# Loads with two buffers or queues of their own, and a rounding step moved to one engine, in an 8-core state-space and ternary-FFN layer

## The edit

Four things. In the projection tiles the loads of the next tile wait for the previous tile's last evicted product instead of its stores, and they use semaphores of their own (`xp0`, `xp1`, `sz0`, `sz1`). Both passes over a weight matrix alternate between two halves of the load buffer. The groups 1, 4 and 7 of the hidden values are rounded like the others.

```diff
     for ti in range(9):
-        dep = ph5 + x2t[-1:]
+        dep = ph5 + y4e_prev[-1:]
         lxp = [P.dma(w1f[:, mo * 256:mo * 256 + wn],
                      capd(s_xp2, mo * 128 * TLOC + c0, [[TLOC, 128], [1, wn]]),
-                     after=dep) for mo in range(KD)]
+                     after=dep, tag=f"xp{mo % 2}") for mo in range(KD)]
         lsz = [P.dma(sb_st2.ap()[:, mo * 256:mo * 256 + wn],
                      capd(s_sz, mo * 128 * TLOC + c0, [[TLOC, 128], [1, wn]]),
-                     after=dep) for mo in range(KD)]
+                     after=dep, tag=f"sz{mo % 2}") for mo in range(KD)]
...
-                     after=[lxp[mo]] + gate[-2:])
+                     after=[lxp[mo]] + gate[-2:] + (wi4_prev if mo < 2 else []))
...
-        bi = bcast_read(sb_abc.ap()[:, 0:wn], R_I1, c0, wn, after=[crI] + dep)
-        bm = bcast_read(sb_bbc.ap()[:, 0:wn], R_MI, c0, wn, after=[crM] + dep)
+        bi = bcast_read(sb_abc.ap()[:, 0:wn], R_I1, c0, wn,
+                        after=[crI] + dep + a3_prev)
+        bm = bcast_read(sb_bbc.ap()[:, 0:wn], R_MI, c0, wn,
+                        after=[crM] + dep + a3_prev)
...
-                      ps[mo % 4].ap()[:, 0:wn], ALU.add, ALU.add, after=mms + ut)
+                      ps[mo % 4].ap()[:, 0:wn], ALU.add, ALU.add,
+                      after=mms + ut + (x2sp_prev if mo == 0 else []))
...
     def quant_weight(d_w, NOUT, NIN, vc_s, vc_si, after):
+        par_last = [list(after), list(after)]
         for r in range(kout):
-            lw = P.dma(xhf[:, 0:NIN], capd(d_w, r * 128 * NIN, [[NIN, 128], [1, NIN]]),
-                       after=list(after) + acc[-1:])
-            ab = act(xlf[:, 0:NIN], xhf[:, 0:NIN], AF.Abs, after=[lw] + acc[-1:])
+            pq_ = r % 2
+            lw = P.dma(xhf[:, pq_ * NIN:pq_ * NIN + NIN],
+                       capd(d_w, r * 128 * NIN, [[NIN, 128], [1, NIN]]),
+                       after=par_last[pq_], tag=f"wq{pq_}")
+            ab = act(xlf[:, 0:NIN], xhf[:, pq_ * NIN:pq_ * NIN + NIN], AF.Abs,
+                     after=[lw] + acc[-1:])
             rd = vred(colw[:, 125:126], xlf[:, 0:NIN], ALU.add, after=[ab])
+            par_last[pq_] = [ab]
...
+        par_last = [[b1_, b2_], [b1_, b2_]]
         for r in range(kout):
-            lw = P.dma(xhf[:, 0:NIN], capd(d_w, r * 128 * NIN, [[NIN, 128], [1, NIN]]),
-                       after=toks[-2:])
+            pq_ = r % 2
+            xo_ = pq_ * NIN
+            lw = P.dma(xhf[:, xo_:xo_ + NIN],
+                       capd(d_w, r * 128 * NIN, [[NIN, 128], [1, NIN]]),
+                       after=par_last[pq_], tag=f"wq{pq_}")
...
+            par_last[pq_] = tps_[-1:]
...
-            if gq % 3 == 1:
+            if False:
                 f1 = floor_tri_act(bigb[:, gq * 1024:gq * 1024 + 512],
```

More of the change, by code:

```diff
@@ L854, in build_program @@
     x2t = []
+    y4e_prev, wi4_prev, a3_prev, x2sp_prev = [], [], [], []
     for ti in range(9):
@@ L893, in build_program @@
                      sb_xl.ap()[:, mo * TSPL + c0: mo * TSPL + c0 + wn], ALU.add,
-                     after=[y2l] + ut[-1:])
+                     after=[y2l] + ut[-1:] + (a3_prev if mo == 0 else []))
             u2 = vtt(usl, tsl, sb_abc.ap()[:, 0:wn], ALU.mult, after=[u1, bi])
@@ L950, in build_program @@
                                  ysl, after=[a3_] + x2t[-1:]))
+            a3_prev = [a3_]
+        y4e_prev, wi4_prev, x2sp_prev = y4e[-1:], [wi4], x2t[-1:]
     ph6 = P.bar()
@@ L979, in quant_weight @@
         toks = [b1_, b2_]
+        par_last = [[b1_, b2_], [b1_, b2_]]
         for r in range(kout):
-            lw = P.dma(xhf[:, 0:NIN], capd(d_w, r * 128 * NIN, [[NIN, 128], [1, NIN]]),
-                       after=toks[-2:])
[L983 to L990, removed]
+            pq_ = r % 2
[3 more added lines that the diff above has]
+                       after=par_last[pq_], tag=f"wq{pq_}")
+            q1 = vts(xhf[:, xo_:xo_ + NIN], xhf[:, xo_:xo_ + NIN], vc(vc_s), None,
+                     ALU.mult, after=[lw, b2_])
+            q2 = vts(xlf[:, xo_:xo_ + NIN], xhf[:, xo_:xo_ + NIN], 0.5, None,
+                     ALU.is_ge, after=[q1])
+            q3 = vts(xhf[:, xo_:xo_ + NIN], xhf[:, xo_:xo_ + NIN], -0.5, None,
+                     ALU.is_lt, after=[q2])
+            q4 = vtt(xhf[:, xo_:xo_ + NIN], xlf[:, xo_:xo_ + NIN],
+                     xhf[:, xo_:xo_ + NIN], ALU.subtract, after=[q3])
+            tps_ = []
             for k in range(kin):
                 bank = ps[5] if k % 2 == 0 else ps[6]
-                tp = tpose(bank.ap()[:, 256:384], xhf[:, k * 128:(k + 1) * 128],
+                tp = tpose(bank.ap()[:, 256:384], xhf[:, xo_ + k * 128:xo_ + (k + 1) * 128],
                            sb_id.ap(), after=[q4] + toks[-2:])
@@ L999, in quant_weight @@
                 toks.append(ev)
+                tps_.append(tp)
+            par_last[pq_] = tps_[-1:]
         return toks
```

## The program it belongs to

```python
# attention-like part; its end is what the change touches first
y = x_mean @ W_C.T + D_skip * x_proj
y = y * z                                  # z = silu(...)
y = y @ W_out.T + b_out                    # then + residual
x = x + layernorm(y)
# feed-forward part
def act_quant(x):                          # per token
    scale = 127.0 / clip(max(abs(x), axis=-1), 1e-05)
    return clip(round(x * scale), -128, 127) / scale
def weight_quant(w):                       # one scale for the matrix
    scale = 1.0 / clip(mean(abs(w)), 1e-05)
    return clip(round(w * scale), -1, 1) / scale
h = act_quant(x) @ weight_quant(w1).T      # 1024 -> 4096
h = silu(depthwise_conv1d(h, width 3))
h = act_quant(h) @ weight_quant(w2).T      # 4096 -> 1024
x = x + layernorm(h)
```

## Baseline

| | before |
|---|---|
| time, median of 3 runs | 10258.34 us (10244.22 to 10289.93) |
| profiled execution | 10258.46 us, span 10256.9 us |
| busy: TensorE, VectorE, ScalarE, GpSimd | 28%, 31%, 14%, 4% of the span |
| chain that ended last | VectorE 30%, TensorE 26%, DMA 19%, ScalarE 11%, issue 10% |
| TensorE clock granted, mean | 0.599 |

### Profiler output for the unedited kernel

One profiled execution on the slowest core, in us unless ns is written; L12 is line 12 of the kernel. 1 busy time (PEld: TensorE's weight loads), 2 busy tenths in 40 slices (PEclk: granted clock), 3 DMA queues, 4 the chain that ended last, 5 costly groups with the idle time before them and its releaser, 6 DMA issues.

```text
span 10256.9 us, 48525 instructions; the slowest of 8 cores (10201.2 to 10256.9 us)
## 1 busy us (share of the span) xinstructions
PE 2902.3 (28%) x12120; PEld 1442.0 (14%) x12144; DVE 3213.2 (31%) x6150; ACT 1476.3 (14%) x2629; POOL 405.6 (4%) x452
## 2 busy tenths in 40 slices
PE   3545452125565333330122010110101011102454
PEld 1121212001233322220001000000101000001121
DVE  0111111011212022222334554545455454534212
ACT  0111111111001200001001313222231322320000
POOL 0000000000000000000000101011010101100000
PEclk9955555555777566665556565555656565555677
DMA  1010101110111011111110000000000000021121
GB/s 32 25 43 25 43 26 41 28 34 25 35 36 42 17 25 29 29 29 57 39 35 11 13 8 11 5 11 5 11 12 9 11 5 11 1 82 41 41 65 55
DMA packets 184920, 283.23 MB, mean 28 GB/s; under 512 B 76689, under 2 KB 139371, under 8 KB 180229
## 3 DMA queue, kind: packets, MB, share of 16 engines
q1 hardware_dynamic: 179528, 263.35, 8.7%
q0 software_dynamic: 5120, 16.78, 0.6%
HBM read 223.21 MB, written 55.10 MB: 27 GB/s over the span
## 4 chain that ended last, share of the span: by engine, by line
DVE 30%; PE 26%; DMA 19%; ACT 11%; issue 10%; SPq 2%; DVEq 1%; POOL 1%; ACTq 0%; POOLq 0%
PE ps L240 20%; ACT a_st L269 8%; PE ps L243 6%; DVE a_xh L261 4%; DMA a_xh<-w 4%; DMA a_st<-s_logat 3%; DVE a_xh L257 2%; DVE a_st L261 2%; DVE a_xh L249 2%; DVE a_w L249 2%; DMA s_wlo<-a_wr 2%; DMA s_rows<-t_tiny 2%; SPq L82 2%; DMA a_st<-s_sz 2%; DVE a_xl L249 2%
## 5 line engine op out<-in xcount | busy, mean ns | idle before, releaser
L240 PE MATMUL ps<-a_st,c_o1f 128*1 128x256 f32 (+3 forms) x992 | 413.8, 531 | 1564.8 <-ACT a_st L269 1512.7
L269 ACT ACTIVATE a_st<-a_st,t_colw 128x512 f32<-128x512 f32 x768 | 553.8, 721 | 73.1 <-ACT a_st L269 3.0
L243 PE MATMUL ps<-c_id,a_xtm 128*128 128x128 f32 (+3 forms) x728 | 274.3, 443 | 761.3 <-DMA s_wlo<-a_wr 321.2
L243 PE MATMUL ps<-c_id,a_xh 128*128 128x128 f32 (+1 forms) x536 | 238.3, 445 | 851.6 <-DVE a_xh L249 586.5
L240 PE MATMUL ps<-a_xh,a_w 128*128 128x512 bf16 (+2 forms) x1640 | 383.1, 395 | 338.3 <-DMA s_xp<-a_st 128.1
L240 PE MATMUL ps<-a_xtm,a_w 128*128 128x258 bf16 x2048 | 293.2, 289 | 626.9 <-DVE a_xtm L261 457.5
L261 DVE SCALAR_TENSOR_TENSOR a_xh<-a_xh 128x1024 f32<-128x1024 f32 x320 | 418.3, 1307 | 34.0 <-DVE a_xh L257 0.9
L249 DVE TENSOR_TENSOR a_xl<-ps,a_xh 128x256 bf16<-128x256 f32 (+1 forms) x264 | 110.0, 417 | 866.3 <-ACT a_xh L269 866.3
L249 POOL TENSOR_TENSOR a_xh<-a_xl,t_bt 128x256 f32<-128x256 f32 x256 | 268.7, 1079 | 2415.7 <-DMA t_bt<-s_rows 1384.9
L240 PE MATMUL ps<-t_bt,a_st 128*128 128x16 f32 x1024 | 228.2, 373 | 327.8 <-ACT a_st L269 327.8
L240 PEld LDWEIGHTS ps<-a_st,c_o1f 128*1 128x1 f32 x992 | 68.1, 85 | 1742.9 <-issue 1723.8
(11 more groups left out here) (179 smaller groups left out, 4801.1 us busy)
## 6 DMA issues: line engine op xcount, KB each, us to landing
a_st<-s_logat SPq DMA_DIRECT2D x64, 512.0 KB, 4.0
a_xh<-w SPq DMA_DIRECT2D x64, 512.0 KB, 3.9
a_xh<-w SPq DMA_DIRECT2D x16, 2048.0 KB, 8.1
a_xtm<-xp SPq DMA_DIRECT2D x48, 512.0 KB, 4.7
s_hq<-a_big POOLq DMA_DIRECT2D x64, 256.0 KB, 3.2
a_xh<-s_hq SPq DMA_DIRECT2D x128, 128.0 KB, 3.7
a_st<-s_x SPq DMA_DIRECT2D x64, 129.0 KB, 3.7
s_xp<-a_st SPq DMA_DIRECT2D x8, 1025.0 KB, 5.7
```

The lines of the kernel that those rows point to most:

```text
L240: e.matmul(o, l, r, start=s1, stop=s2), after=after)
L243: return P.op(T, lambda e, o=out, i=in_, d=ident: e.transpose(o, i, d), after=after)
L269: return P.op(eng, lambda e, o=out, i=in_, f=func, kw=kw: e.activation(o, i, f, **kw), after=after)
```

## Measured

New time over old: 0.9083, so faster.

| | before | after |
|---|---|---|
| time, median | 10253.51 us (8 runs) | 9312.92 us (9302.59 to 9357.29, 8 runs) |
| ratio to before, 95% interval | 1 | 0.9083 (0.9067 to 0.9100) |
| TensorE clock granted, mean of the slowest core | 0.599 | 0.605 |
| chain that ended last: VectorE, TensorE, DMA, ScalarE | 30, 26, 19, 11% | 35, 28, 15, 5% |

A forecast was written before the change was run, and what follows sets the result against it. The prediction held that no engine is full where the change acts: chains of steps bound the stages. Savings of 340 + 160 + 384 + 35 = 919 us gave about 9340 us, range 9250 to 9460, faster 0.97.

The forecast's parts named there:

- The rounding of the hidden values: Hidden groups: a group with the ScalarE chain takes 36.4 us, one without 20.4; 24 groups times 16.0, 384 us saved.
- ScalarE free for the next tile's statistics: Feed-forward tiles: the next tile's statistics no longer queue behind group 7; a few us in seven tiles, 35 us saved.
- The weights: Weight passes: two halves hide all but each pass's first load, 62 x 3.9 + 14 x 8.1 = 355 us, taken as 340.
- The projection tiles: Projection tiles: sz loads with fresh semaphores save 136 us in nine tiles, the stores' landing 28 us; together 160.
- the stores' landing: Projection tiles: next loads no longer wait for the last store to land; eight times 3.5 us or so, 28 us.
- no deep prefetch: Projection tiles: new loads still stand behind the last store in the issuing queue; only the store's landing goes, 28 us.
- The rival: Weights, projection tiles, hidden groups: paired loads contend, winning nothing; moved rounding lengthens VectorE's path; about 10570 us, slower 0.02.
- the forecast's bound: Hidden groups, in the slower case: the moved rounding adds up to 24 x 13 us of VectorE work.

## Afterwards

### Why the prediction was right, term by term

The forecast was 9340 us, 9250 to 9460, and faster; the kernel took 9312.92. The main cause of the 941 us is that three chains in which an engine waited for something that need not have been on its path were cut, in this order of worth: ScalarE's rounding of three hidden groups in eight, with the next tile's statistics behind it (436 us, measured by putting it back alone), the latency of 80 weight loads (365 us, from the stages' lengths on core 0; 360 on average over the cores), and eight sz loads that waited for each other in each projection tile (121 us, measured by putting back their old semaphore alone). With 14 us for the wait for the stores, again put back alone, these make 936 of 941.

The mechanisms were in the main those that the forecast named. That its sum of 919 us came so near is in part luck: the weights were put 25 us too low and the projection tiles 25 us too high, and the two cancel.

**The rounding of the hidden values.** The forecast said: a group with the ScalarE chain takes 36.4 us and one without it 20.4, 16.0 less in 24 groups, 384 us, because VectorE stands idle while ScalarE works through each half. Right in mechanism and size: with the chain back in groups 1 and 4 of each tile the kernel lost 254 us, 15.9 a group. Only group 7, the last of a tile, was worth more, 36.5 less 19.0 in eight tiles, 140 us instead of 128. VectorE's list is run in order, so its next group could not fill the 14.55 us of each half. Though VectorE became busier (3213 to 3487 us) and ScalarE idler (1476 to 859 us), the time fell.

**ScalarE free for the next tile's statistics.** Said: with group 7 off ScalarE, the next tile's statistics no longer queue behind it, a few us in seven tiles, 35. Right, and nearly so in size. With group 7 alone back, besides groups 1 and 4, the kernel lost another 182 us; 140 of them are the group's own, and the other 42 are the 5.3 to 6.7 us in seven tiles in which VectorE waited for the sums of the squares.

**The weights.** Said: with two halves of the buffer, all but the first load of each pass are hidden, 355 us, cut to 340 for fear that the 8.1 us loads outlast the work on a block. The stages gave 250.6 and 114.1, together 365 on core 0 and 360 on average, so the cut was wrong: a block of w2's mean pass keeps ScalarE and VectorE busy for 3.62 and 4.42 us in turn, 8.55 with the gaps, and no load of that pass after its first was waited for, though on some cores they took up to 11.5 us. What the forecast did not see is that the two halves are not all of it. With every block in one half again, but the new waits kept, the kernel lost only 265 us. The other 100 us came from where the wait was put: a load used to wait for VectorE's sum, or for the last copy out of PSUM, and now waits only for the last operation that reads the buffer. A block of w1's mean pass took 6.7 us before, 5.28 with one half and the new waits, and 2.79 with two halves: (6.7 - 5.28) x 31 = 44 us are had without a second buffer.

**The projection tiles.** Said: the sz loads serialised by their semaphore's count, 15 us in nine tiles, 136 us, and the stores' landing, 28 us. The mechanism was right, and both sizes were high: with the sz loads' old semaphore put back alone the kernel lost 121 us, with the wait for the stores put back alone 14. The first was mis-sized because the issues were counted (18.7 to 3.75 us) and not the moment when the gate may begin: from the first xp load to the gate it is some 23.6 us in most tiles of core 0 before and 10.1 after, 13.5 us less, for the loads that are now in flight together land later each (median of the sz loads of core 0 from issue to landing 3.4 us, 2.3 before). The Trainium skill, in "DMA: Bandwidth & Descriptors", section "Anatomy of one DMA — SWDGE (gpsimd) path", puts a fixed cost of about 2.0 us on each DMA, mostly the confirmation that the last byte has landed, whatever its size. The loads of this case are issued by SyncE, not by the path that the page describes; the 2.3 us (median; 2.0 to 3.6 on core 0) that each 128 KB load took when it waited for the one before is of that size. The second term took 3.5 us for a store's landing, an estimate from a weight load; the traces show 2.3 us on the way to the first xp load in eight tiles, 18 us, of which the kernel's time shows 14.

The forecast also said that no deep prefetch would come, because the new tile's loads stand behind the last store in SyncE's list. That held: with the wait for the stores back, only 14 us came back, not the whole of what the tiles had gained. Loosening the `after` of an operation does nothing for it while the operation ahead of it in the same list still waits.

**The rival** was a slower kernel at 10570 us: loads in pairs contend so that nothing is won, and the moved rounding lengthens VectorE's path. Loads do contend, but what it adds is hidden or small: two 2 MB loads in flight together took 8 and 12.5 us, and the sz loads of core 0 some 1.1 us more each, at the median, than one by one. The rounding did give VectorE 274 us more work, 11.4 a group (the forecast's bound, from no row, was 13), and it fell into time in which VectorE had stood idle.

### What to carry to other kernels

Ask of a stage in which no engine is busy what each engine waits for, and count the length of one round, not the busy time: moving work from an idle engine to the busiest one saved 436 us here, because the busiest one had been waiting for it in an ordered list. For a load that follows its buffer's reader, first put the wait on the last operation that reads the buffer, and then add the second half; they were worth about 100 and 265 us of the weights' 365. Look in a recorder or a framework for tokens that are resolved late: a barrier list (here `ph5`) that holds a DMA's semaphore can make a row of independent DMAs wait for each other, and in the trace that shows as issues spread by one landing time each.

### What the runs showed of the hardware

The time from the start of the kernel to the first xp load, which no run's change touches, differed on one core between kernels: 3581.7 us on core 2 before, 3648.4 after, 3613.3 with the wait for the stores back. That is 67 us, more than several of the effects here, and its cause was not looked for; so stages are compared from their own start, and on several cores.

VectorE's rounding steps are 0.69 and 1.23 us long by themselves and 1.02 and 1.56 while GpSimd prepares the next group. A group after, its first steps and a pair of its later ones:

```profile
5353.01 1.02 DVE L257 TENSOR_SCALAR a_xh<-a_xh 128x1024 f32<-128x1024 f32 x1
5354.13 1.56 DVE L261 SCALAR_TENSOR_TENSOR a_xh<-a_xh 128x1024 f32<-128x1024 f32 x1
...
5358.59 0.69 DVE L257 TENSOR_SCALAR a_xh<-a_xh 128x1024 f32<-128x1024 f32 x1
5359.39 1.23 DVE L261 SCALAR_TENSOR_TENSOR a_xh<-a_xh 128x1024 f32<-128x1024 f32 x1
```

Four steps of a group are 0.33 us longer each, 1.3 us of its 20.3. In group 7, beside which GpSimd has no next group to prepare, every step is 0.69 or 1.23 us long, and the group takes 19.0 us. The Trainium skill, in "SBUF — State Buffer", section "🔬 SBUF: two separate sides", says that these two engines share one pair of ports, as a lock that a GpSimd operation, or a VectorE operation of certain kinds, holds for its whole length while the other is blocked. The trace agrees that they get in each other's way, but shows no step blocked for as long as a GpSimd operation lasts: four GpSimd operations of some 1.2 us stand beside these steps, and each step grows by the same 0.33 us, whether it is 0.69 or 1.23 us long. Why it is this much stays open.
